# An eight-batch transformer stack on one core: batch loop written out, attentions reordered, key scores issued as a group of their own

## The chip, the cores and the metric

The kernel runs on one core of one Trainium2 chip. The metric is the device time of one execution in microseconds. The runs of the kernel before took 3171.65, 3173.07 and 3177.56 us, so its median is 3173.07 us.

## The reference, cut to what matters

Eight sequences ("batches") of 512 tokens by 128 channels pass through four blocks in a row:

```python
x = layernorm(x + attn_A(x))      # 16 heads of 8, rope, causal
x = layernorm(x + ffn_L0(x))      # two local layers, see below
x = layernorm(x + attn_C(x))      # 16 heads of 8, no mask; attn_C itself returns x + ...
x = layernorm(x + block_D(x))     # x + causal attn on conv(layernorm(x)); then x + experts
```

The second block is two layers of an attention within windows of 64 (8 heads of 64, xpos rotation), each followed by a gated feed-forward of 341 columns. The experts are four feed-forwards of 512 columns, all computed for every token, of which an argmax picks one. Batches do not depend on each other. Within one batch everything does, in this order: attention A, local layer 0, local layer 1, attention C, attention D, experts.

## The kernel before, in words

There are 24 large attentions (A, C and D of each of eight batches), each over 16 heads by four tiles of 128 rows, handled in 32 pairs of heads. For one pair the kernel does two passes. **Scores** (`scores`, L492) are taken queries by keys, only so that VectorE can take the row maximum (`maximum`, L1198, the reduction is L1203). **Key scores** (`keys`, L519) are taken keys by queries, with the maximum already inside, so that ScalarE can take the exponential at once (L911), and TensorE then weighs the values (`weigh`, L529, matmul L539). A and D are causal, so a mask is first written into the bank by a matmul with the identity (`score_masks`, L481, matmul L490; `key_masks`, L510, matmul L517). C has no mask. The scores run 11 pairs ahead of the key scores (`LEAD` = 22 units), and the last 11 steps of one attention already take the first scores of the next (`nxt`). Where an attention starts without that, it is "alone": its projections (`pa`), its transposes (`kq`) and its first 11 score pairs (`lead`) come first, after the previous attention has ended.

One step of the attention's `loop` (L594) before the change: wait for the previous exponential, masks of the key scores; then wait for the previous maximum, masks of the scores, the two key matmuls, the two score matmuls. The key matmuls use the 32-row groups of heads h and h+1, the score matmuls those of the other two heads:

```python
                    key_masks(S, p)
                    if X:
                        yield
                        ...
                        score_masks(X, m)
                    keys(S, p)
                    if X:
                        scores(X, m)
                    yield
```

The other work: `local_layer` (L669) and `local_ffn` (L789) are the two local layers, here called L; they use two PSUM banks of their own and form one long chain from engine to engine. An expert set (`expert`, L555) is 34 small steps on TensorE; 16 of them (matmuls L571, L573) alternate with ScalarE and VectorE, and all of them use the two banks of the scores, so no score can be taken meanwhile.

Every engine's instructions are a fixed order written out by hand as strings of letters (`TURNS`, L1429). `side_by_side` (L236) reads one letter and issues the next step of the part that the letter names. There are six such strings per engine: three for the start, one for the body of a loop over the batches that runs five times (L310), two for the end. In the loop, waits compare against a register that is worked out per batch. The order of the attentions is

```
A0 | A1 | C0 A2 D0 C1 A3 D1 C2 A4 D2 C3 A5 D3 C4 A6 D4 C5 A7 D5 C6 | D6 C7 | D7
```

where a bar stands before an attention that is alone. The local layers of batch b run beside C(b-1), A(b+1) and D(b-1), and for batch 7 beside D5, C6 and D6. The experts of batches 0 to 4 are spread over the two attentions after D of their batch, those of 5 over C6 and D6, those of 6 over C7 and D7, those of 7 come last by themselves. Weights come in two groups of DMAs; all engines wait for the second group (`loaded`, L302) after A0.

Of the kernel before, what the change touches and what calls it, by code (L numbers as in the profile page):

```python
# [3 lines left out]

# [19 lines left out]
def network_kernel(nc: bass.Bass, ins, consts, out: bass.AP):  # L24
# [6 lines left out]
    with ctx:  # L31
# [41 lines left out]
        one = sb("one", [P, 1])  # L73
# [4 lines left out]
        xa = sb("xa", [P, NT, C])  # L78
# [9 lines left out]
        held = sb("held", [P, 1])  # L88
# [36 lines left out]
        nm = sb("nm", [P, NT, WIN])  # L125
# [3 lines left out]
        l_p = l_c[:, 2:4, :, :].rearrange("p a h d -> p (a h d)").rearrange("p (x n) -> p x n", n=L)  # L129
        l_oT, hidT, gel = l_T[:, 0:4], l_T[:, 0:3], l_T[:, 4:7]  # L130
# [105 lines left out]
        def side_by_side(turns, *runs):  # L236

            for c in turns:
                next(runs[PARTS.index(c)])
            for run in runs:  # L240
                assert next(run, None) is None

# [4 lines left out]
        def batch_loop(eng, turns, parts):  # L247

            def part(name, *links):
                return parts[name](*links) if name in parts else iter(())
# [11 lines left out]
            def stage(S, prv, nxt, old, after, more=None, base=None):  # L264


                runs = [part("loop", S, nxt, prv, old, more)]
                if prv:
                    runs += [part("pf", prv, after, base), part("kq", S, 6, 8, prv, (prv, "res", 1))]
                    after = (S, "kq", 8)  # L270
                if nxt:
                    runs.append(part("pa", nxt, S, after))
                    after = (nxt, "qkv", 4)
                runs.append(part("pg", S, 0, prv or old, after))
                after = (S, "ctx", 1)
                if nxt:
                    runs.append(part("kq", nxt, 0, 4, S, after))
                    after = (nxt, "kq", 4)
                runs.append(part("pg", S, 1, prv or old, after))
                after = (S, "ctx", 2)  # L280
                if nxt:
                    runs.append(part("kq", nxt, 4, 6, S, after))
                    after = (nxt, "kq", 6)
                runs.append(part("pg", S, 2, prv or old, after))
                if not nxt:
                    runs += [part("tail", S), part("pf", S, (S, "ctx", 3), base)]
                return runs

            def alone(S, old, after):

                return [part("pa", S, old, after), part("kq", S, 0, 4, old, (S, "qkv", 4)),
                        part("kq", S, 4, 6, old, (S, "kq", 4)), part("kq", S, 6, 8, old, (S, "kq", 6)), part("lead", S, old)]

            def layers(b, prv):
                return [part("local", b, 0, prv), part("ffn", b, 0), part("local", b, 1, None), part("ffn", b, 1)]

            def experts(b):
                return [part("mstart", b), part("picks", b), part("mend", b)]

            A0, A1, C0 = (0, "A"), (1, "A"), (0, "C")  # L300
            side_by_side(turns[0], *alone(A0, None, None), *stage(A0, None, None, None, (A0, "kq", 8)))
            eng.wait_ge(loaded, 16 * n_loads["rest"])  # L302
            side_by_side(turns[1], *alone(A1, A0, (A0, "res", 1)),
                         *stage(A1, None, None, A0, (A1, "kq", 8), None, (0, 1)), part("base", 0, None), *layers(0, None))
            side_by_side(turns[2], *alone(C0, A1, (A1, "res", 1)),
                         *stage(C0, None, (2, "A"), A1, (C0, "kq", 8)),
                         *stage((2, "A"), C0, (0, "D"), None, (C0, "ctx", 3)),
                         part("base", 1, C0), *layers(1, 0))

            with eng.Fori(0, B - 3) as b:  # L310
                D_, C_, A, D1 = (b, "D"), (b + 1, "C"), (b + 3, "A"), (b + 1, "D")
                more = spread(b, (9, 31), (0, 29))
                side_by_side(turns[3], *stage(D_, (b + 2, "A"), C_, None, ((b + 2, "A"), "ctx", 3), None, (b + 1, 1)),
                             *stage(C_, D_, A, None, (D_, "ctx", 3), more[0]),
                             *stage(A, C_, D1, None, (C_, "ctx", 3), more[1]),
                             *experts(b), part("base", b + 2, C_), *layers(b + 2, b + 1))
            b = B - 3
            D_, C_, D1, C2, D2 = (b, "D"), (b + 1, "C"), (b + 1, "D"), (b + 2, "C"), (b + 2, "D")
            m5, m6 = spread(b, (9, 31), (0, 29)), spread(b + 1, (9, 31), (0, 29))
            side_by_side(turns[4], *stage(D_, (b + 2, "A"), C_, None, ((b + 2, "A"), "ctx", 3), None, (b + 1, 1)),  # L320
                         *stage(C_, D_, None, None, (D_, "ctx", 3), m5[0]),
                         *alone(D1, C_, (C_, "res", 1)), *stage(D1, None, C2, C_, (D1, "kq", 8), m5[1]),
                         *stage(C2, D1, None, None, (D1, "ctx", 3), m6[0]),
                         *alone(D2, C2, (C2, "res", 1)), *stage(D2, None, None, C2, (D2, "kq", 8), m6[1]),
                         *experts(b), *experts(b + 1), part("base", b + 2, C_), *layers(b + 2, b + 1))
            last = spread(b + 2, (0, 21))[0]
            side_by_side(turns[5], part("steps", [last[p] for p in sorted(last)]), *experts(b + 2))
# [4 lines left out]
        def _(sp):  # L332
# [15 lines left out]
            def load_x(b):  # L348
                sp.dma_start(xin[:, :, :], x_of(ins["L0_attn_x"][bass.ds(b, 1)])).then_inc(sem("L", "x"), 16)

            def store(b):
                sp.wait_ge(*at("S", "y", b, 1))
                sp.dma_start(x_of(out[bass.ds(b, 1)]), yo[:, :, :]).then_inc(sem("S", "stored"), 16)

            def shift_values(b, l):
# [3 lines left out]
                sp.dma_start(l_v2[WIN:P, 1:NT], l_v[WIN:P, 0:NT - 1]).then_inc(sem(s, "v2"), 16)  # L359

# [44 lines left out]
            def next_x(b):  # L405
                sp.wait_ge(*at("A", "used", b, 1))
                load_x(b + 1)

            next_x(0)
            shift_values(0, 0)  # L410
            shift_values(0, 1)
            next_x(1)
            shift_values(1, 0)
            shift_values(1, 1)
            with sp.Fori(0, B - 3) as b:
                next_x(b + 2)
                shift_values(b + 2, 0)
                shift_values(b + 2, 1)
                store(b)
            shift_values(B - 1, 0)  # L420
            shift_values(B - 1, 1)
            store(B - 3)
            store(B - 2)
            store(B - 1)
            sp.wait_ge(*at("S", "stored", B, 16))

        @block.tensor
        def _(pe):  # L430
# [156 lines left out]
            def steps(todo):  # L587
                free = None
                for x in todo:
                    if free:  # L590
                        pe.wait_ge(*free)
                    free = yield from expert(x)

            def loop(S, nxt, prv, old, more):  # L594
                free = None
                for p in range(PAIRS):
# [6 lines left out]
                    key_masks(S, p)  # L603
                    if X:
                        yield
# [50 lines left out]
            def pf(S, after, base=None):  # L656
# [12 lines left out]
            def local_layer(b, l, prv):  # L669
                s = str(l)  # L670
                if l == 0:
                    pe.wait_ge(*at("A", "done", b, 1))
                    if prv is not None:
                        pe.wait_ge(*at("1", "out", prv, 1))
                else:
                    pe.wait_ge(*at("0", "out", b, 1))
                transpose4(xa if l == 0 else l_m, bank(LO)).then_inc(sem(s, "xT_ps"), 1)
# [147 lines left out]
            batch_loop(pe, TURNS["pe"], dict(steps=steps, pa=pa, kq=kq, lead=lead, loop=loop, tail=tail, pg=pg, pf=pf, local=local_layer, ffn=local_ffn))  # L825
# [3 lines left out]
        def _(act):  # L829
# [64 lines left out]
            def steps(todo):  # L894
# [38 lines left out]
            def pf(S, after, base=None):  # L933
# [5 lines left out]
            def local_layer(b, l, prv):  # L939
# [48 lines left out]
            batch_loop(act, TURNS["act"], dict(steps=steps, pa=pa, kq=kq, lead=lead, loop=loop, tail=tail, pf=pf, local=local_layer, ffn=local_ffn))  # L988
# [3 lines left out]
        def _(pool):  # L992

            nc.gpsimd.memset(m_half[:, :], -0.5).then_inc(sem("S", "stored"), 16)
            nc.gpsimd.memset(one[:, :], 1.0)
# [7 lines left out]
            nc.gpsimd.memset(nm[:, :, :], 0.0)  # L1003
# [15 lines left out]
            def pf(S, after, base=None):  # L1019
# [4 lines left out]
            def local_layer(b, l, prv):  # L1024
# [26 lines left out]
            def base(b, prv):  # L1051
                pool.wait_ge(*at("A", "done", b, 1))
                if prv:
                    pool.wait_ge(*on(prv, "res", 1))
# [509 lines left out]
```

## Time and profile before

| what | value |
|---|---|
| median of three runs | 3173.07 us |
| profiled execution, its own time | 3180.95 us |
| span of the profiled execution, first to last instruction | 3179.1 us |
| TensorE matmul busy | 2587.8 us, 81% of the span |
| TensorE weight load, VectorE, ScalarE, GpSimd busy | 46%, 57%, 44%, 17% |
| mean granted TensorE clock | 0.908 |

The profiled execution is 7.9 us above the median. A busy TensorE is counted from the start of a matmul to its modelled end, so two matmuls that run at the same time count once. The page's chain of work that ended last lies on TensorE for 48%, on "issue" for 25%, on VectorE for 15% and on ScalarE for 8%.

### The profile page before, as it was taken

To read this page: it belongs to the slowest core of one execution; us is meant where nothing else is said; L and a number is where in the kernel's file an instruction comes from. 1 tells how busy PE (TensorE), PEld (TensorE's weight loads), DVE (VectorE), ACT (ScalarE), POOL (GpSimd) and SP (SyncE) were. 2 spreads that over 40 slices of the span, in tenths; PEclk is the share of its full clock that TensorE was granted. 3 is DMA by queue.
4 is the path that set the end of the run, shared out by engine and by line. 5 is a ranking of instruction groups with operands and counts; after the bars stand their busy time and mean duration, and the time that the engine had idled before them with its cause. 6 is when DMAs were issued, how large, how long until landed. Compare 5 with 4: busy or idle time off the path is not lost.

```text
span 3179.1 us, 55115 instructions
## 1 busy us (share of the span) xinstructions
PE 2587.8 (81%) x21198; PEld 1451.2 (46%) x21312; DVE 1810.2 (57%) x3636; ACT 1412.9 (44%) x2105; POOL 552.4 (17%) x346
## 2 busy tenths in 40 slices
PE   4788578778889888988898888988898887876675
PEld 2344334444555444544555454644454445432343
DVE  3263275637665766566665767577666655453433
ACT  1334145435554546455544555454545552433221
POOL 0031230403040303012120304030302121000000
PEclk9578889989999999999999999999998998867679
DMA  4000000000000000000000000000000000000000
GB/s 119 4 13 1 16 12 1 13 1 16 1 13 1 11 11 4 10 9 13 1 13 9 13 1 13 5 17 2 13 1 4 13 1 13 1 4 1 1 4 4
DMA packets 24097, 32.10 MB, mean 10 GB/s; under 512 B 6242, under 2 KB 20492, under 8 KB 22796
## 3 DMA queue, kind: packets, MB, share of 16 engines
q1 hardware_dynamic: 23820, 28.30, 3.6%
q8 instruction: 187, 3.06, 0.4%
q14 instruction: 90, 0.74, 0.1%
HBM read 11.28 MB, written 2.10 MB: 4 GB/s over the span
## 4 chain that ended last, share of the span: by engine, by line
PE 48%; issue 25%; DVE 15%; ACT 8%; POOL 3%; SPq 0%; DMA 0%; DVEq 0%; ACTq 0%; POOLq 0%
PE ps L525 7%; PE ps L539 7%; DVE stack L1203 6%; ACT prob L911 4%; PE ps L693 3%; PE ps L571 3%; PE ps L580 2%; PE ps L490 2%; PE ps L475 2%; PE ps L573 2%; PE ps L718 2%; PE ps L761 2%; PE ps L517 2%; PE ps L459 2%; PE ps L498 1%
## 5 line engine op out<-in xcount | busy, mean ns | idle before, releaser
L1203 DVE TENSOR_REDUCE stack<-ps 128x2 fp32r<-128x1024 f32 (+3 forms) x768 | 734.7, 957 | 623.0 <-PE ps L498 610.3
L911 ACT ACTIVATE prob<-ps 128x1024 f32<-128x1024 f32 (+3 forms) x768 | 623.5, 812 | 823.8 <-PE ps L525 821.4
L1012 POOL TENSOR_TENSOR rstd<-mv,m_half 128x4 f32<-128x4 f32 x64 | 64.6, 1009 | 2120.7 <-DVE mv L1112 2120.7
L525 PE MATMUL ps<-QM,KT 32*128 32x512 f32 (+3 forms) x1536 | 362.2, 467 | 71.3 <-DVE stack L1203 51.6
L498 PE MATMUL ps<-KT,QT 24*128 24x512 f32 (+3 forms) x1536 | 363.8, 470 | 1.4 <-DVE stack L1203 1.3
L525 PEld LDWEIGHTS ps<-QM,KT 32*128 32x128 f32 x1536 | 152.9, 194 | 216.5 <-issue 104.8
L1031 POOL TENSOR_TENSOR l_c<-l_c,l_T 128x512 f32<-128x512 f32 x128 | 165.3, 1298 | 396.1 <-DVE l_T L1314 395.3
L517 PE MATMUL ps<-mask_h,ident_h 128*128 128x128 bf16 x1024 | 150.3, 231 | 99.1 <-ACT prob L911 79.2
L693 PE MATMUL ps<-lw_qkv,xsT 128*128 128x512 f32 x384 | 211.0, 650 | 17.0 <-DVE l_T L1314 11.6
L517 PEld LDWEIGHTS ps<-mask_h,ident_h 128*128 128x128 bf16 x1024 | 82.2, 100 | 294.1 <-issue 231.2
L490 PE MATMUL ps<-mask_h,ident_h 128*128 128x128 bf16 x1024 | 152.0, 233 | 74.3 <-DVE stack L1203 32.1
L1218 DVE SCALAR_TENSOR_TENSOR eact<-eact,ps 128x512 f32<-128x512 f32 x128 | 88.1, 688 | 190.7 <-ACT eact L892 188.8
L1035 POOL TENSOR_TENSOR ssum<-ssum,m_half 128x16 f32<-128x16 f32 x64 | 188.2, 2940 | 41.7 <-DVE ssum L1324 38.8
L571 PE MATMUL ps<-yo,e_wv 128*128 128x512 f32 x256 | 152.3, 679 | 41.5 <-DVE stack L1203 22.2
L892 ACT ACTIVATE eact<-ps 128x512 f32<-128x512 f32 x128 | 76.8, 600 | 191.1 <-PE ps L571 191.1
L498 PEld LDWEIGHTS ps<-KT,QT 24*128 24x128 f32 x1536 | 152.1, 195 | 12.5 <-issue 6.9
L475 PE MATMUL ps<-ident,stack 128*128 128x128 f32 x768 | 132.4, 298 | 29.6 <-DVE stack L1185 14.5
L539 PE MATMUL ps<-prob,vaug_C 128*32 128x512 f32 x1024 | 149.4, 658 | 1.2 <-ACT prob L911 1.2
L490 PEld LDWEIGHTS ps<-mask_h,ident_h 128*128 128x128 bf16 x1024 | 79.6, 102 | 143.7 <-DVE stack L1203 62.6
L833 ACT ACTIVATE l_T<-ps 128x512 f32<-128x512 f32 x192 | 109.2, 598 | 71.3 <-PE ps L699 51.9
L580 PE MATMUL ps<-e_pr,eact 128*128 128x128 f32 x1024 | 132.8, 293 | 9.9 <-DVE eact L1223 5.8
L580 PEld LDWEIGHTS ps<-e_pr,eact 128*128 128x128 f32 x1024 | 130.1, 209 | 20.2 <-DVE eact L1223 9.0
(179 smaller groups left out, 4390.1 us busy)
## 6 DMA issues: line engine op xcount, KB each, us to landing
l_v<-l_v SPq DMA_DIRECT2D x16, 520.0 KB, 4.5
l_v<-l_v SPq DMA_DIRECT2D x16, 390.0 KB, 5.8
xin<-in_L_attn_x_dram SPq DMA_DIRECT2D x8, 256.0 KB, 2.8
e_wv<-in_L_ffn_expert_wv_dram SPq DMA_DIRECT2D x1, 2048.0 KB
out_dram<-yo SPq DMA_DIRECT2D x8, 256.0 KB, 2.3
lw_qkv<-in_L_ffn_wqkv_dram SPq DMA_DIRECT2D x1, 1536.0 KB
e_pr<-n_L_ffn_expert_proj_dram SPq DMA_DIRECT2D x4, 256.0 KB
lw<-in_L_ffn_w_dram SPq DMA_DIRECT2D x1, 682.0 KB
```

Of the source, the lines that this page charges most:

```text
L475: last = nc.tensor.transpose(ps[:, PB, t * P:(t + 1) * P], stack_f[:, which, t, g * HG:(g + 1) * HG, :].rearrange("p h s -> p (h s)"), ide ...
L490: nc.tensor.matmul(ps[:, SC + x, i * P:(i + 1) * P], ident_h[:, :], causal_qk, start=True, stop=True)
L498: nc.tensor.matmul(ps[:, SC + x, 0:N], QT[r:r + MSLOT, g, i * P:(i + 1) * P], KT[r:r + MSLOT, g, 0:N], start=(s == "C"), stop=True, skip_g ...
L517: nc.tensor.matmul(ps[:, SK + x, 0:P], ident_h[:, :], causal_kq, start=True, stop=True)
L525: nc.tensor.matmul(ps[:, SK + x, 0:L - q0], KT[r:r + SLOT, g, j * P:(j + 1) * P], QM[r:r + SLOT, g % 2, q0:L], start=(s == "C"), stop=True ...
L539: nc.tensor.matmul(ps[r:r + SLOT, PV, q0:L], v_of(s, j, h), prob[:, slot(n), q0:L], start=(j == 0), stop=True, skip_group_check=True).then ...
L571: nc.tensor.matmul(bank(SC), e_wv[:, e, j * P:(j + 1) * P], hTM, start=True, stop=True).then_inc(sem("M", "g_ps"), 1)
L580: m = nc.tensor.matmul(ps[:, SC, t * P:(t + 1) * P], eact[:, i, t * P:(t + 1) * P], e_pr[:, n, i, :], start=(i == 0), stop=(i == 3))
L693: nc.tensor.matmul(bank(LO + u % 2), xsT[:, t * P:(t + 1) * P], lw_qkv[:, l, p * 512:(p + 1) * 512], start=True, stop=True).then_inc(sem(s ...
L911: nc.scalar.activation(prob[:, slot(n):slot(n) + 2, q0:L], ps[:, SK:SK + 2, 0:L - q0], ACT.Exp, scale=float(HD) ** -0.5).then_inc(sem(s, " ...
L1035: nc.gpsimd.tensor_tensor(ssum[:, t, :], ssum[:, t, :], m_half[:, 0:2 * LH], ALU.pow).then_inc(sem(s, "rn"), 1)
L1203: nc.vector.tensor_reduce(stack[:, 0, i, h:h + 2, MSLOT], ps[:, SC:SC + 2, 0:N], X, ALU.max, negate=True).then_inc(sem(s, "mx"), 1)
```

## The change

The batch loop and the strings per section are gone. `chains` builds five chains of steps (S: loops, leads, experts in gaps; P: projections, transposes, outputs; L: local layers; M: expert norms; X: one addition on GpSimd), and each engine has one string over the whole program that picks the next chain. SyncE has such a string too. Waits compare against constants. The order of the attentions becomes

```
A0 | A1 | A2 | C0 A3 D0 C1 A4 D1 C2 A5 D2 C3 A6 D3 C4 A7 D4 C5 | D5 C6 | D6 C7 | D7
```

The local layers of batch b run beside C(b-1), A(b+2), D(b-1) (batch 0 beside A1 and A2, batch 7 beside C6 and D6). The experts of batches 5, 6 and 7 come as a block in the gaps before D6, before D7 and at the end; the steps of the others stay spread over the two attentions that follow. `xa` has two buffers, `nm` lies in `l_p` and is no longer cleared. The core of the diff:

```diff
+            def others_loaded():
+                eng.wait_ge(loaded, 16 * n_loads["rest"])
+                yield
...
+            def attentions(order, cuts, steps):
+                for i, S in enumerate(order):
+                    before = order[i - 1] if i else None
+                    if i in GAPS:
+                        all_steps(GAPS[i], before)
...
+                    if i == 0 and "ffn" in parts:
+                        for c in "LP":
+                            chain[c].append(others_loaded())
...
+            run = {c: chain_of(*chain[c]) for c in CHAINS}
+            for c in turns:
+                next(run[c])
...
-            with eng.Fori(0, B - 3) as b:
...
             def loop(S, nxt, prv, old, more):
...
                     key_masks(S, p)
+                    keys(S, p)
+                    yield
                     if X:
-                        yield
                         if m == 0:
                             pe.wait_ge(*on(S, "mx", PAIRS))
                         if free:
                             pe.wait_ge(*free)
                             free = None
                         score_masks(X, m)
-                    keys(S, p)
-                    if X:
                         scores(X, m)
-                    yield
+                        yield
...
-            def steps(todo):
-                free = None
+            def steps(todo, before):
+                free = on(before, "mx", PAIRS)
                 for x in todo:
-                    if free:
-                        pe.wait_ge(*free)
+                    pe.wait_ge(*free)
                     free = yield from expert(x)
+                pe.wait_ge(*free)
+                yield
...
+CUTS = [0, 1, 2, 3, 19, 21, 23]
+GAPS = {21: 5, 23: 6, 24: 7}
+PLACES = {b: ((9, 31), (0, 29)) for b in range(B - 1)}
 TURNS = {
...
+    "pe": (
+        "PLPPPPPPSPSPSPSPSPSPSSSSSSSSSSSSSSSSSSSSSSSSSSSSSSSSSSSSPSSSSSSSSSSSSSSSSSSSSSPSSSSSSSSSSSSSSPSSSSSSSPPPPPPLPL"
...
+    "act": (
+        "LPPPPPPPPPSSSSSSSSSSSSSSSSSSSSSSSSSSSSSSSSSSSSSSSPPPLLLLLLLLLLLLLLLLPLPLLPPPPPLLPSLSLSSLSLSSLSSLLSLLSSSSSSLSL"
```

The first step of chain L is the wait for all weights. The strings of ScalarE, VectorE and GpSimd begin with L, that of TensorE has it second.

## Rows read from the trace of the kernel before

**Rows 1.** Stretches cut at ends of attentions: length, busy us of each engine, PEclk, DMA.

```profile
core 0: us, PE busy (x) PEld busy (x) DVE busy (x) ACT busy (x) POOL busy (x), PEclk, DMA share, GB/s
147.00:310.00 163.00, 134.40 (x1064) 74.47 (x1071) 80.15 (x154) 65.14 (x96) 36.56 (x21) 0.81 0.03 7
310.00:416.00 106.00, 64.60 (x578) 40.12 (x583) 36.97 (x91) 23.04 (x34) 30.11 (x18) 0.82 0.05 12
...
2299.20:2422.30 123.10, 109.19 (x1091) 68.12 (x1096) 73.96 (x170) 52.84 (x83) 6.32 (x6) 0.96 0.01 4
...
2617.20:2732.00 114.80, 86.52 (x818) 54.17 (x823) 63.20 (x130) 39.32 (x60) 18.39 (x12) 0.90 0.04 9
2732.00:2829.60 97.60, 76.81 (x445) 38.52 (x443) 48.52 (x83) 34.15 (x56) 1.01 (x1) 0.74 0.01 4
2829.60:2922.30 92.70, 66.79 (x310) 27.81 (x310) 36.77 (x72) 36.45 (x43) 1.01 (x1) 0.78 0.00 0
2922.30:3087.40 165.10, 112.60 (x604) 60.21 (x604) 61.38 (x129) 40.67 (x67) 3.02 (x3) 0.71 0.01 2
3087.40:3179.10 91.70, 53.46 (x204) 28.92 (x204) 35.44 (x92) 10.35 (x17) 2.02 (x2) 0.89 0.01 3
```

**Rows 2.** The same view for one batch of the loop, end of D1 to end of D2.

```profile
1152.20:1493.50 341.30, 299.79 (x2649) 172.75 (x2664) 222.08 (x454) 176.24 (x265) 68.43 (x41) 0.96 0.04 9
```

**Rows 3.** Waits of TensorE over three batches (1152.2 to 2174.3): us, times, longest.

```profile
PE ps L517 <- ACT prob L911: 22.3, 30, 2.1
PE ps L525 <- DVE stack L1203: 15.8, 24, 1.1
PE ps L517 <- issue: 9.7, 3, 3.3
...
PE ps L490 <- DVE stack L1203: 8.2, 18, 0.7
```

**Rows 4.** Timeline of TensorE, masks, key scores and scores together: start, us.

```profile
1006.17 0.28 PE L517 MATMUL ps<-mask_h,ident_h 128*128 128x128 bf16 x2
1006.28 0.28 PE L490 MATMUL ps<-mask_h,ident_h 128*128 128x128 bf16 x2
1006.49 0.33 PE L525 MATMUL ps<-QM,KT 32*128 32x128 f32 x2
...
1243.13 0.50 PE L525 MATMUL ps<-QM,KT 32*128 32x512 f32 x2
1243.14 0.50 PE L498 MATMUL ps<-KT,QT 24*128 24x512 f32 x2
1243.57 1.07 PE L539 MATMUL ps<-prob,vaug_C 128*32 128x512 f32 x8
```

**Rows 5.** Timeline of TensorE, scores alone in D6 and key scores alone in C7.

```profile
2678.31 0.50 PE L498 MATMUL ps<-KT,QT 24*128 24x512 f32 x2
2678.74 1.15 PE L739 MATMUL ps<-l_v,l_c 128*64 128x65 f32 x32
...
2680.52 0.33 PE L498 MATMUL ps<-KT,QT 24*128 24x128 f32 x2
2680.77 0.66 PE L505 MATMUL ps<-ident,stack 128*128 128x128 f32 x4
...
2907.25 0.49 PE L525 MATMUL ps<-QM,KT 32*128 32x512 f32 x2 [0.65 <-ACT prob L911]
2907.68 1.07 PE L539 MATMUL ps<-prob,vaug_C 128*32 128x512 f32 x8
2908.96 0.50 PE L525 MATMUL ps<-QM,KT 32*128 32x512 f32 x2 [0.22 <-ACT prob L911]
```

**Rows 6.** Line 310, the loop over batches, on TensorE's sequencer: min/median/max ns.

```profile
L310 PEldq COMPARE_BRANCH  x5: 83/4764/5033, 1039.9 to 2401.7; - x5
```

**Rows 7.** Stretch of 1 us in which the weight loads end.

```profile
44.00:45.00 1.00, 1.00 (x6) 0.86 (x6) 0.43 (x1) 0.00 (x0) 0.00 (x0) 1.00 0.27 63
```

**Rows 8.** Timeline, ScalarE's first instruction (the first step of A0).

```profile
22.57 1.28 ACT L833 ACT_TABLE_LOAD   x1 [22.57 <-PE ps L436]
```

More of the change, by code:

```diff
@@ L3 @@
 from contextlib import ExitStack
+from itertools import chain as chain_of
 B, L, C = 8, 512, 128
@@ L285, in stage @@
                 if not nxt:
-                    runs += [part("tail", S), part("pf", S, (S, "ctx", 3), base)]
-                return runs
+                    part("tail", S)
+                    part("pf", S, (S, "ctx", 3))
             def alone(S, old, after):
[L291 to L295, printed above, removed]
@@ L326, in batch_loop @@
-            last = spread(b + 2, (0, 21))[0]
-            side_by_side(turns[5], part("steps", [last[p] for p in sorted(last)]), *experts(b + 2))
+                part("pa", S, old, after)
+                part("kq", S, 0, 4, old, (S, "qkv", 4))
+                part("kq", S, 4, 6, old, (S, "kq", 4))
+                part("kq", S, 6, 8, old, (S, "kq", 6))
+                part("lead", S, old)
+            def attentions(order, cuts, steps):
[3 more added lines that the diff above has]
+                        all_steps(GAPS[i], before)
+                    nxt = order[i + 1] if i + 1 < len(order) and i + 1 not in cuts else None
+                    if i in cuts:
+                        alone(S, before, (before, "res", 1) if before else None)
+                        stage(S, None, nxt, before, (S, "kq", 8), steps.get(S))
+                    else:
+                        stage(S, before, nxt, None, (before, "ctx", 3), steps.get(S))
+                    if i == 0 and "ffn" in parts:
+                        for c in "LP":
+                            chain[c].append(others_loaded())
@@ new lines, in all_steps @@
+            def all_steps(b, before):
+                table = spread(b, (0, 21))[0]
+                part("steps", [table[p] for p in sorted(table)], before)
+            steps = {}
+            for b in range(B):
+                if b in GAPS.values():
+                    continue
+                i = ORDER.index((b, "D"))
+                for S, table in zip(ORDER[i + 1:i + 3], spread(b, *PLACES[b])):
+                    steps[S] = table
+            attentions(ORDER, CUTS, steps)
+            all_steps(GAPS[len(ORDER)], ORDER[-1])
@@ L329, in network_kernel @@
+            for b in range(B):
+                part("base", b)
+                for l in range(2):
+                    part("local", b, l)
+                    part("ffn", b, l)
+                part("mstart", b)
+                part("picks", b)
+                part("mend", b)
+            run = {c: chain_of(*chain[c]) for c in CHAINS}
+            for c in turns:
+                next(run[c])
+            for c in CHAINS:
+                assert next(run[c], None) is None
         n_loads = {"first": 0, "rest": 0}
@@ L823, in local_ffn @@
                     yield
-            batch_loop(pe, TURNS["pe"], dict(steps=steps, pa=pa, kq=kq, lead=lead, loop=loop, tail=tail, pg=pg, pf=pf, local=local_layer, ffn=local_ffn))
+            chains(pe, TURNS["pe"], dict(steps=steps, pa=pa, kq=kq, lead=lead, loop=loop, tail=tail, pg=pg, pf=pf, local=local_layer, ffn=local_ffn))
         @block.scalar
@@ L986, in local_ffn @@
                     yield
-            batch_loop(act, TURNS["act"], dict(steps=steps, pa=pa, kq=kq, lead=lead, loop=loop, tail=tail, pf=pf, local=local_layer, ffn=local_ffn))
+            chains(act, TURNS["act"], dict(steps=steps, pa=pa, kq=kq, lead=lead, loop=loop, tail=tail, pf=pf, local=local_layer, ffn=local_ffn))
         @block.gpsimd
@@ L1416, in mend @@
                 yield
-            batch_loop(dve, TURNS["dve"], dict(steps=steps, pa=pa, kq=kq, lead=lead, loop=loop, pg=pg, pf=pf, local=local_layer, ffn=local_ffn,
+            chains(dve, TURNS["dve"], dict(steps=steps, pa=pa, kq=kq, lead=lead, loop=loop, pg=pg, pf=pf, local=local_layer, ffn=local_ffn,
                                  mstart=mstart, picks=picks, mend=mend))
```

307 lines of the change are left out of this document (146 added, 161 removed).

## The prediction

> **What bounds the kernel now.** I read the view by stretches first, cut where attentions end: A0 at 147, A1 at 310, C5 at 2299.2, A7 at 2422.3, C6 at 2617.2, D6 at 2829.6, C7 at 2922.3, D7 at 3087.4 [rows 1]. Two regimes stand side by side. In the loop one batch takes 341.3 us, of which TensorE is busy 299.8, at a clock of 0.96 [rows 2]: TensorE is the bound, and 41.5 us per batch are its waits. At both ends the bound is latency: beside the second local layer of batch 0 (310 to 416) TensorE is busy 61% of the time, and from C6's end it idles 28, 21, 26 and 52 us in four stretches, before 91.7 us for the last expert set alone [rows 1]. Then I read whom TensorE waits for. Over three batches, key masks wait 22.3 us for exponentials, key matmuls 15.8 us for row maxima, score masks 8.2 us for the same, and 9.7 us are "issue", three times, once per turn of the loop [rows 3].
>
> **The price of the split.** Here the timeline decides. Two key and two score matmuls of 512 columns start within 10 ns of each other, and the next matmul starts 0.44 us after the first [rows 4]. Two score matmuls alone take 0.43 us to the next start, two key matmuls alone 0.43 us, and two of 128 columns 0.25 us [rows 5]. So four matmuls on four row groups cost what two cost, and a separate group is paid in full. By a straight line between these, 256 and 384 columns take 0.31 and 0.37. A pair of masks takes 0.11 us when another mask follows, and 0.21 when a row-group matmul follows [rows 4], so a split also pays 0.10 for a second such step. For A and D, over eight pairs, the widths of keys (512, 512, 384, 384, 256, 256, 128, 128) and of scores (256, 384, 384, 512, 512, 128, 128, 256) give 0.37 us per pair together, the wider one, and 0.34 + 0.34 apart: with the mask step 0.40 us more for every pair, since masks now always stand between. C has no masks, so its scores still run beside the keys where the written order puts them next to each other. In a typical batch that is so for 12 of the 21 pairs inside C and for 2 of 11 that follow keys of D. A batch then pays 32 x 0.40 beside A, 21 x 0.40 and 9 x 0.34 beside D, 9 x 0.43 and 11 x 0.34 beside C: **32 us of TensorE more**.
>
> What it gives back: keys no longer wait for the maximum, and the score group fills the wait for the exponential. These waits are [rows 3] (22.3 + 15.8 + 8.2) / 3 = 15.4 us per batch; events last 0.5 to 0.7 us and the filler is 0.3 to 0.4, so I take 11 us off. What TensorE does meanwhile is no cover any more, since it is the bound. Bounds: nothing absorbed, +32 per batch; the whole 15.4 and as much again by a better order, 0. Five batch periods lie between the ends of C0 and C5: **5 x (32 - 11) = +105**. A0, A1 and A2, alone, have 21 such pairs each, 25 us in all, where TensorE waits more: **+12** (0 to 25).
>
> **The loop written out.** TensorE's branch takes 4.8 us four times, the fifth falls through at 83 ns [rows 6]. TensorE's visible idle time there is 3.2 us a turn [rows 3], the rest passes beside running matmuls: **-13**. The register steps of the loop's waits go too; no idle time is named after them [rows 3], I take 0. The Trainium skill ("Runtime: NRT & Kernel Launch", Instruction fetch mechanics) says that a taken branch out of the fetched pages stalls until its target is fetched; by that the whole 4.8 us would go, -19, and the sum would be 6 us lower. The row of the idle time is nearer, and I keep it.
>
> **The wait for weights.** `others_loaded` is the first step of ScalarE's, VectorE's and GpSimd's strings and the second of TensorE's. Before, that wait came after A0. The weight DMAs end in the first third of the microsecond from 44 [rows 7], and ScalarE begins A0 at 22.57 [rows 8]. Behind the wait is queued everything: the first copy, the projections, A0. Nothing hides it: **+22** (20 to 24). The DMA order of SyncE's loads is unchanged, and its later loads and stores only move with the attentions.
>
> **Start.** A1 keeps its 163 us beside local layer 0. A2 now stands beside the second layer, where 41 us of TensorE idle time lay, but its own chain of alone steps is like A1's: I give it 150 us in place of the 106 [rows 1], +44, and -13 where C0 to C1 carry fewer steps of local layers: **+31** (10 to 50).
>
> **End.** Before, C5's end to the last instruction takes 880 us [rows 1], with A7 (123) in it. After, A7 lies before D4. C5 carries no scores of a next A, **-20**. Then: D5, alone, with all of layer 6.1, half of 7.0 and 21 expert steps, some 170 us of TensorE at the loop's share of 0.87: 195. C6: 82, against 100, with 5 expert steps instead of 13. D6: set 5 runs in the gap beside its projections, layer 7.1 beside both, 195 against 212. C7: 27 pairs at 1.71 us, the period of keys alone behind the exponential [rows 5], with 17 us of ends: 63 against 93. D7: 31 expert steps first, at 91.7 / 34 each some 70 us with D7's projections beside them, then 11 score pairs, 32 pairs at 1.7 and the output: 150 against 165. Set 7: 92. Sum 777, **-103**. Both together -123 (-160 to -60). The new cuts before A2 and D5 are in these numbers: each is covered by a local layer; without that cover a cut costs D6's bare projections, a good part of the 28 us of idle time after 2617.
>
> `xa`'s second buffer takes a wait off A's output, `nm` without its clearing takes one GpSimd step off the start; both lie beside DMAs or layers and count nothing.
>
> **Sum.** +22 + 12 + 105 - 13 + 31 - 123 = +34 on the span of 3179.1. The profiled execution lies 8 us above the median; I add the difference to the median 3173: **3207 us**, 1% slower.
>
> **Rivals.** *The idle time takes the split (faster).* Mechanism: TensorE's 41.5 us of waits per batch come from a strict order; with keys free of the maximum the waits shrink by as much as the groups cost. For it: 15.4 us of the waits hang on just these chains. Against it: 32 is twice that. The point is a batch period of 353 us (the other terms sum to -58 with the loop's -13 put to the period, 58 / 5 above 341.3). At 341 the sum is 22 + 31 - 123 - 13 = -83: 3090 us. Chance 0.36. *They cancel:* a period near 353, 3173 us, 0.08. *The end gives less:* the blocks of experts hold the score banks, so that `lead` waits for all 31 steps; if D5, D6 and D7 take 210, 212 and 165 and nothing is absorbed in A0 to A2, the sum is 34 + 47 + 13: 3267. Chance 0.14. The Trainium skill ("TensorEngine Tiling (Array Packing)", Key Properties) says that each change of the tiling mode drains the engine. The trace shows this only ahead of a row-group matmul, 0.10 us, and not behind one: keys before weights and before a full-width matmul both take 0.43. Paid behind the group too, it would add about 7 us per batch and land in this rival. *The change does not split:* if the scores still ran beside the keys across the masks, this would be the first rival; masks and keys already stand one after the other [rows 4].
>
> **Numbers.** The forecast itself has 0.42, with the last rival 0.56 slower; 0.36 faster; 0.08 within 0.2%, about what a measurement of this kernel can tell from no change. The range reaches from the first rival's time to past the last one's: 3088 to 3282.
>
> **What would show it.** Right: ScalarE's first instruction at 44 to 46; L490 between L525 and L498 and the score group 0.25 to 0.43 us long; a batch period of 355 to 365 with TensorE busy above 0.9; no branch; C7 and D7 20 to 40 us shorter together. Wrong: a period below 350, which would mean that the waits gave way to the split, or an end from C5 not shorter than 850.

## The result, and the profile after

The changed kernel takes 3124.4 us (median of four runs, 3117.39 to 3128.64) against 3172.36 for the kernel before: a ratio of 0.9848, with a 95% interval of 0.9819 to 0.9876. It is 1.5% faster. The forecast was 3207 us and slower; the time lies inside the range, on the other side of zero.

The profiled execution has a span of 3126.9 us, 52.2 less than before. TensorE is busy for 2798.2 us, 210 more than before, and idle for 328.7, 263 less. So the price is there, and more idle time than the price is gone. The stretches, cut where the same attentions end (A0, A1, C0, C1, C4, C5, C6, D6, C7, D7), of the kernel after:

```profile
core 0: us, PE busy (x) PEld busy (x) DVE busy (x) ACT busy (x) POOL busy (x), PEclk, DMA share, GB/s
0.00:175.50 175.50, 104.86 (x472) 47.43 (x472) 42.21 (x75) 34.21 (x51) 3.87 (x16) 1.00 0.20 56
175.50:337.30 161.80, 142.75 (x1095) 81.67 (x1102) 91.94 (x177) 66.14 (x104) 57.55 (x32) 0.91 0.04 8
337.30:621.70 284.40, 255.97 (x2123) 142.73 (x2134) 177.03 (x329) 141.96 (x201) 63.99 (x38) 0.95 0.04 9
621.70:938.50 316.80, 306.99 (x2577) 172.64 (x2589) 200.37 (x392) 162.11 (x244) 44.44 (x28) 0.96 0.03 8
938.50:1989.90 1051.40, 1006.60 (x7947) 570.46 (x7992) 676.84 (x1359) 510.39 (x776) 207.26 (x123) 0.95 0.03 8
1989.90:2297.40 307.50, 289.26 (x2389) 163.83 (x2403) 196.17 (x401) 154.41 (x235) 69.33 (x41) 0.98 0.04 8
2297.40:2587.20 289.80, 259.80 (x2120) 149.09 (x2133) 178.57 (x362) 138.25 (x205) 68.68 (x40) 0.95 0.04 8
2587.20:2783.40 196.20, 180.06 (x1364) 105.35 (x1368) 125.44 (x253) 79.86 (x130) 37.21 (x22) 0.96 0.03 7
2783.40:2857.50 74.10, 58.53 (x263) 22.89 (x264) 27.84 (x50) 34.55 (x39) 1.01 (x1) 0.63 0.00 1
2857.50:3033.90 176.40, 138.15 (x661) 67.59 (x659) 70.44 (x151) 44.27 (x73) 3.02 (x3) 0.72 0.01 2
3033.90:3126.90 93.00, 55.19 (x204) 29.42 (x204) 35.30 (x92) 10.33 (x17) 2.01 (x2) 0.87 0.01 3
```

The same view of the kernel before, for the stretches that [rows 1] do not show in these cuts: A1 to C0, C0 to C1, C1 to C4, C4 to C5.

```profile
309.80:576.60 266.80, 196.67 (x1725) 110.89 (x1736) 138.72 (x252) 110.69 (x153) 60.86 (x35) 0.89 0.04 9
576.60:937.40 360.80, 300.84 (x2534) 169.83 (x2546) 221.34 (x446) 175.98 (x267) 97.14 (x56) 0.92 0.04 10
937.40:1961.40 1024.00, 899.28 (x7947) 518.21 (x7992) 666.35 (x1359) 528.84 (x792) 205.31 (x123) 0.97 0.04 9
1961.40:2299.20 337.80, 296.41 (x2649) 171.34 (x2664) 222.04 (x453) 176.31 (x264) 68.45 (x41) 0.97 0.04 9
```

Set beside the forecast, whose terms fall into the same stretches (a period's 21 us less 2.6 for the loop, the 13 us of local layers between C0 and C1, the 20 us of C5):

| stretch | before | after | difference | forecast |
|---|---|---|---|---|
| to the end of A0 | 146.8 | 175.5 | +28.7 | 22 + 4 = +26 |
| A1 | 163.0 | 161.8 | -1.2 | +4 |
| A1 to C0 | 266.8 | 284.4 | +17.6 | 44 + 4 = +48 |
| C0 to C1 | 360.8 | 316.8 | -44.0 | 18 - 13 = +5 |
| C1 to C4, three batches | 1024.0 | 1051.4 | +27.4 | 3 x 18.4 = +55 |
| C4 to C5 | 337.8 | 307.5 | -30.3 | 18 - 20 = -2 |
| C5 to the end | 879.9 | 829.5 | -50.4 | -103 |
| sum | 3179.1 | 3126.9 | -52.2 | +34 (rounded terms: 33) |

So the forecast missed in both directions. It was 80 us too high between A1 and C1, 28 too high in the steady batches, 28 too high before C5, and 53 too low at the end.

The steady batch of the kernel after, three of them from D1's end to D4's, in the row that answers to [rows 2], and whom TensorE waits for there, which answers to [rows 3] (us, times, longest):

```profile
1146.90:2198.90 1052.00, 1006.94 (x7948) 570.54 (x7996) 677.96 (x1360) 510.88 (x775) 207.24 (x123) 0.95 0.03 8
```

```profile
PE ps L489 <- DVE eact L1220: 8.2, 6, 2.2
PE ps L497 <- DVE stack L1200: 6.9, 8, 1.1
PE ps L489 <- DVE stack L1200: 5.6, 9, 1.1
...
PE ps L497 <- DVE eact L1220: 2.7, 3, 0.9
PE ps L524 <- ACT prob L910: 2.7, 3, 1.2
...
PE ps L516 <- ACT prob L910: 2.3, 3, 0.8
```

And the same three batches of the kernel before:

```profile
1152.20:2174.30 1022.10, 897.46 (x7947) 517.57 (x7992) 666.26 (x1361) 528.88 (x793) 205.32 (x123) 0.97 0.04 9
```

A batch takes 1052.0 / 3 = 350.7 us, 335.6 of it busy and 15.0 idle. Before, it was 340.7, with 299.2 busy and 41.5 idle. Of the 22.3 us of key masks (now L516) behind exponentials in [rows 3], 2.3 are left, and the 15.8 us of key matmuls (now L524) behind maxima are gone. The maximum still holds up score masks and scores.

A piece of C2 and A5, TensorE alone, answers to [rows 4]. L516 and L524 are now the masks and matmuls of the key scores, L489 and L497 those of the scores:

```profile
1294.15 0.28 PE L516 MATMUL ps<-mask_h,ident_h 128*128 128x128 bf16 x2
1294.36 0.44 PE L524 MATMUL ps<-QM,KT 32*128 32x384 f32 x2
1294.73 1.12 PE L692 MATMUL ps<-lw_qkv,xsT 128*128 128x512 f32 x2
...
1299.51 0.28 PE L489 MATMUL ps<-mask_h,ident_h 128*128 128x128 bf16 x2
1299.71 0.49 PE L497 MATMUL ps<-KT,QT 24*128 24x512 f32 x2
1300.14 0.85 PE L538 MATMUL ps<-prob,vaug_A 128*32 128x384 f32 x8
```

Key scores and scores are two groups, with steps of a local layer between. From start to next start the first takes 0.37 us for 384 columns, the second 0.43 for 512, and each has its masks, some 0.2 us, ahead: the prices of the forecast. ScalarE's first instruction answers to [rows 8]:

```profile
45.00 1.28 ACT L832 ACT_TABLE_LOAD   x1 [45.00 <-DMA e_pr<-n_L_ffn_expert_proj_dram]
```

### The profile page after: what moved, and what is told of

It is laid out like the page before. It is cut to its first block, busy times and chain, and to the rows that moved or that the text cites. A ratio compares the mean times of both kernels' runs of the same rounds, so it can differ in the third digit from the quotient of the medians.

```text
span 3126.9 us, 51881 instructions
## 1 busy us (share of the span) xinstructions
PE 2798.2 (89%) x21199; PEld 1553.1 (50%) x21312; DVE 1822.2 (58%) x3636; ACT 1376.5 (44%) x2073; POOL 558.4 (18%) x344
## 4 chain that ended last, share of the span: by engine, by line
PE 77%; DVE 11%; issue 5%; ACT 5%; SPq 1%; POOL 0%; DMA 0%; DVEq 0%; POOLq 0%; ACTq 0%
PE ps L538 10%; PE ps L524 9%; PE ps L497 8%; PE ps L692 5%; PE ps L570 3%; PE ps L489 3%; PE ps L579 3%; PE ps L474 3%; PE ps L516 3%; DVE stack L1200 3%; PE ps L811 2%; PE ps L738 2%; ACT prob L910 2%; PE ps L572 2%; PE ps L717 2%
## 5 line engine op out<-in xcount | busy, mean ns | idle before, releaser
L497 PE MATMUL ps<-KT,QT 24*128 24x512 f32 (+3 forms) x1536 | 366.2, 473 | 22.3 <-DVE stack L1200 17.0
L524 PE MATMUL ps<-QM,KT 32*128 32x512 f32 (+3 forms) x1536 | 361.9, 467 | 24.8 <-ACT prob L910 19.7
L524 PEld LDWEIGHTS ps<-QM,KT 32*128 32x128 f32 x1536 | 154.6, 196 | 215.6 <-issue 158.4
L497 PEld LDWEIGHTS ps<-KT,QT 24*128 24x128 f32 x1536 | 152.9, 195 | 142.5 <-issue 50.8
L489 PE MATMUL ps<-mask_h,ident_h 128*128 128x128 bf16 x1024 | 152.4, 233 | 40.2 <-DVE stack L1200 25.5
L516 PEld LDWEIGHTS ps<-mask_h,ident_h 128*128 128x128 bf16 x1024 | 76.6, 100 | 214.4 <-issue 187.6
L570 PE MATMUL ps<-yo,e_wv 128*128 128x512 f32 x256 | 147.8, 661 | 39.4 <-DVE eact L1220 27.5
L516 PE MATMUL ps<-mask_h,ident_h 128*128 128x128 bf16 x1024 | 151.0, 232 | 26.3 <-ACT prob L910 18.2
L538 PE MATMUL ps<-prob,vaug_C 128*32 128x512 f32 x1024 | 157.9, 693 | 2.3 <-ACT prob L910 2.3
L474 PE MATMUL ps<-ident,stack 128*128 128x128 f32 x768 | 131.3, 296 | 15.3 <-DVE stack L1182 12.1
L489 PEld LDWEIGHTS ps<-mask_h,ident_h 128*128 128x128 bf16 x1024 | 71.8, 100 | 146.4 <-issue 67.9
L579 PE MATMUL ps<-e_pr,eact 128*128 128x128 f32 x1024 | 124.4, 278 | 14.5 <-DVE eact L1220 12.1
L572 PE MATMUL ps<-yo,e_wv 128*128 128x512 f32 x256 | 135.1, 610 | 0.0
## 6 DMA issues: line engine op xcount, KB each, us to landing
xin<-in_L_attn_x_dram SPq DMA_DIRECT2D x8, 256.0 KB, 2.9
out_dram<-yo SPq DMA_DIRECT2D x8, 256.0 KB, 2.3
e_pr<-n_L_ffn_expert_proj_dram SPq DMA_DIRECT2D x4, 256.0 KB
```

The lines of the kernel that those rows point to most:

```text
L474: last = nc.tensor.transpose(ps[:, PB, t * P:(t + 1) * P], stack_f[:, which, t, g * HG:(g + 1) * HG, :].rearrange("p h s -> p (h s)"), ide ...
L489: nc.tensor.matmul(ps[:, SC + x, i * P:(i + 1) * P], ident_h[:, :], causal_qk, start=True, stop=True)
L497: nc.tensor.matmul(ps[:, SC + x, 0:N], QT[r:r + MSLOT, g, i * P:(i + 1) * P], KT[r:r + MSLOT, g, 0:N], start=(s == "C"), stop=True, skip_g ...
L516: nc.tensor.matmul(ps[:, SK + x, 0:P], ident_h[:, :], causal_kq, start=True, stop=True)
L524: nc.tensor.matmul(ps[:, SK + x, 0:L - q0], KT[r:r + SLOT, g, j * P:(j + 1) * P], QM[r:r + SLOT, g % 2, q0:L], start=(s == "C"), stop=True ...
L538: nc.tensor.matmul(ps[r:r + SLOT, PV, q0:L], v_of(s, j, h), prob[:, slot(n), q0:L], start=(j == 0), stop=True, skip_group_check=True).then ...
```

## The experiments

Ratios are to runs of the kernel before on the same chip, whose median is 3175.3 us for the first four kernels and 3170.72 for the last three.

**The split alone, in the kernel before.** The loop's step as in the changed kernel, the strings untouched:

```diff
                     key_masks(S, p)
+                    keys(S, p)
+                    yield
                     if X:
-                        yield
...
                         score_masks(X, m)
-                    keys(S, p)
-                    if X:
                         scores(X, m)
-                    yield
+                        yield
```

> The kernel before with nothing but the split of the loop's step, same strings. 'Full price', as forecast: TensorE busy +32 to 36 us per batch, waits 11 us less, a batch of 341.3 + 21 = 362 us and the whole 3172 + 160 = about 3330 us. 'The split feeds the order': the waits shrink by 25 us per batch as they did in the changed kernel, a batch of about 350 us and the whole about 3245 us.

Measured: 3317.24 us, a ratio of 1.0445 (1.0385 to 1.0505). The stretch from C0 to C1, three steady batches, and two waits in the latter (TensorE's list over 1218.1 to 2293.1):

```profile
605.50:980.20 374.70, 328.15 (x2532) 182.99 (x2546) 221.46 (x447) 174.22 (x266) 96.88 (x56) 0.91 0.04 9
1218.10:2293.10 1075.00, 994.42 (x7947) 564.73 (x7992) 666.75 (x1362) 527.56 (x793) 204.61 (x123) 0.95 0.03 8
```

```profile
PE ps L517 <- ACT prob L910: 10.5, 13, 1.3
...
PE ps L525 <- ACT prob L910: 7.0, 13, 0.9
```

A batch takes 358.3 us: 331.5 busy, 32.3 more than before, and 26.9 idle, 14.6 less. The forecast had 32 and 11, and 362. So a group of its own is paid in full and gives back about 45%. A small part of the 32.3 is not the split's: the granted clock is 0.95 in place of 0.97, and the matmuls of the lines that the edit does not touch are busy for 777.9 us in place of 769.3 in the three batches, summed over their lines, some 3 us per batch.

By itself the split costs 142 us, and the rest of the change must have brought about 190, net of what the wait for weights costs. The two profiles say of what kind these are: from the split alone to the changed kernel the span falls by 189 us (3315.7 to 3126.9), 135 of it idle time of TensorE (463.9 to 328.7) and 54 busy time (2851.8 to 2798.2) of as many matmuls.

**Joined again, where nothing stands between.** The changed kernel with key scores and scores beside each other in 368 steps. The key scores go to the scores, so they now stand behind the wait for the maximum:

```diff
+                    joined = p in JOINED.get(S, ())
                     key_masks(S, p)
-                    keys(S, p)
+                    if not joined:
+                        keys(S, p)
                     yield
...
                         score_masks(X, m)
+                        if joined:
+                            keys(S, p)
                         scores(X, m)
```

> Base is the changed kernel (3124 us; busy TensorE 2798, idle 329). Key scores and scores go out together again in the 368 steps where no other chain's step stands between the two; 262 of these have masks between (75 A-A, 47 A-D, 18 C-A, 122 D-D). Theory 'full price' (a separate group is paid in full and TensorE is the bound): 262 x 0.40 = 105 us less TensorE busy, a third of it given back as waits, so about 3055 us. Rival 'the split feeds the order' (the separate group is what fills the waits): busy falls by the same 105, but idle time rises by as much, 3110 to 3140 us, and the idle time of a steady batch goes from 15 back towards 35 us.

Measured: 3112.0 us (3092.25 to 3135.4), a ratio of 0.978 (0.974 to 0.982), so 0.7% below the changed kernel's ratio, with intervals that touch. The profiled execution is the longest of its four, 23 us above their median. Its three steady batches and its largest wait there:

```profile
1133.80:2201.40 1067.60, 994.32 (x7948) 563.63 (x7996) 680.42 (x1360) 512.89 (x775) 206.47 (x123) 0.93 0.03 8
```

```profile
PE ps L524 <- DVE stack L1204: 13.7, 13, 1.6
```

TensorE's busy time over the whole span falls from 2798.2 to 2719.4, by 79, and its idle time rises from 328.7 to 414.2, by 85. Key scores wait for a maximum again (13.7 us in 13 cases), which they had stopped doing. A steady batch has 24.4 us of idle time, where the rival said towards 35. On the medians 12 us stay of the 79, by the ratios 22. This is nearer to the rival: joined so, the price goes and the waits open. The run does not tell the joining apart from the later place of the key scores.

**Joined also across steps of the local layers.** The same edit with 534 steps in the table.

> As the last, and also joined where only steps of the local layers stand between: 534 steps, 369 of them with masks. 'Full price': 105 + 107 x 0.40 + 35 x 0.43 + 24 x 0.34 = 171 us less busy, 3124 - 114 = about 3010 us. 'The split feeds the order': 3110 us or more, since here the maximum's wait also stands ahead of the key scores across a foreign step.

Measured: 3195.44 us, a ratio of 1.0066 (1.0037 to 1.0095), above the kernel before.

```profile
1157.60:2254.70 1097.10, 983.26 (x7949) 557.35 (x7996) 677.00 (x1361) 508.68 (x775) 207.21 (x123) 0.92 0.03 7
```

```profile
PE ps L504 <- ACT prob L914: 18.9, 23, 1.1
PE ps L516 <- ACT prob L914: 15.5, 15, 1.2
```

A batch is 365.7 us with 37.9 idle, where the changed kernel has 15.0, for 7.9 us less busy time. The two largest waits of the three batches are for exponentials, not for the maximum that the expectation named: exponentials, in turn, wait 370.9 us for key scores in the three batches, 274.0 in the changed kernel. So the run shows what it costs to move the key scores back. That the scores as a step of their own fill the waits is not shown by it; the last experiment joins the other way round.

**The wait for weights put back behind A0.** The step leaves chain L, and the strings lose their first L:

```diff
-                        for c in "LP":
-                            chain[c].append(others_loaded())
+                        chain["P"].append(others_loaded())
...
-        "LPPPPPPPPPSSSS"
+        "PPPPPPPPPSSSS"
```

> The changed kernel with the wait for all weights after A0, as before. If the wait is worth its place in the start: ScalarE's first instruction at 22.5 in place of 45.0 and 3124 - 22 = 3102 us. Rival (A0 runs slower beside the arriving weights, as before, where it took 124 us at a clock of 0.74): part of the 22 us comes back inside A0, or local layer 0 waits for weights, 3112 to 3124 us.

Measured: 3098.97 us, a ratio of 0.9783 (0.974 to 0.9825), 25 us below the changed kernel by the medians and 21 by the ratios. A0, from ScalarE's first instruction at 22.5 to its end:

```profile
22.50:153.20 130.70, 104.10 (x470) 46.80 (x468) 38.21 (x62) 34.24 (x51) 0.00 (x0) 1.00 0.14 42
```

A0 takes 130.7 us beside the arriving weights and 130.5 without them, so nothing is given back: the wait cost what it delayed.

**The loop written out, alone.** In the kernel before:

```diff
-            with eng.Fori(0, B - 3) as b:
+            for b in range(B - 3):
```

> The kernel before with the batch loop written out and nothing else: same strings, waits against constants. By the forecast's term: no branch, four visible idle pieces of 3.2 us go, 3172 - 13 = 3159 us (-0.4%); the branch row's whole duration would be -19 us (-0.6%). Rival: the register steps of the waits cost TensorE in every step too, and the steady batch gets shorter by more than 3.2 us, a whole time of 3140 us or less. Rival on the other side: five times the code has to be loaded and the time does not fall.

Measured: 3186.07 us (12 runs), a ratio of 1.0037 (1.0014 to 1.0059). It is no gain; it is slightly slower. Three steady batches, whose row in the kernel before stands above (1152.20 to 2174.30):

```profile
1157.90:2178.60 1020.70, 902.69 (x7947) 522.13 (x7992) 665.96 (x1360) 526.44 (x790) 205.31 (x123) 0.96 0.03 8
```

The place of the old branch between two of them, in the written-out kernel:

```profile
1390.93 0.27 PE L517 MATMUL ps<-mask_h,ident_h 128*128 128x128 bf16 x2 [0.88 <-ACT prob L911]
...
1392.46 1.11 DVE L1118 TENSOR_SCALAR xb<-xb,mv,rstd 128x128 f32<-128x128 f32 x4 [1.12 <-POOL rstd L1012]
1393.49 0.68 DVE L1203 TENSOR_REDUCE stack<-ps 128x2 fp32r<-128x512 f32 x1
1394.23 0.39 PE L490 MATMUL ps<-mask_h,ident_h 128*128 128x128 bf16 x2 [3.03 <-DVE stack L1203]
```

And the same place in the kernel before:

```profile
1386.32 0.28 PE L517 MATMUL ps<-mask_h,ident_h 128*128 128x128 bf16 x2 [3.27 <-issue]
...
1389.66 0.39 PE L517 MATMUL ps<-mask_h,ident_h 128*128 128x128 bf16 x2 [2.00 <-ACT prob L911]
1390.40 0.40 PE L490 MATMUL ps<-mask_h,ident_h 128*128 128x128 bf16 x2 [0.35 <-DVE stack L1203]
```

The branch lay beside VectorE's layer norm, which stands in VectorE's string ahead of the next row maximum. With the branch gone TensorE comes earlier and stands 3.03 us in front of that maximum instead. What is left of the gain can be read: from the last key scores ahead of the branch to the second ones behind it, 8.9 us became 6.8. A cost of the loop that the forecast had not named is in it: behind the branch ScalarE loads its table again, 1.28 us ahead of the exponential (42 such loads on its line, 38 without the loop).

Over the three batches TensorE's idle time falls from 124.6 to 118.0 us, 2.2 per batch. But its busy time for as many matmuls rises from 897.5 to 902.7, beside a granted clock of 0.96 in place of 0.97, and that takes most of it back. The two profiles as a whole say the same: 4.9 us less idle, 10.9 more busy. The largest single piece lies outside the loop, between A1 and C0, where the profile has 5.9 us more, 5.6 of them busy time of the same 1725 matmuls at 0.86 in place of 0.89. Why the clock comes out lower is not shown.

**The second layer taken away from A2.** In the changed kernel, the 60 local-layer steps of TensorE that run beside A2, and those of the other engines with them, moved behind A2's last step (on GpSimd, A2's norm moved ahead of the layer's last steps). TensorE's string from there on:

```diff
-PLLPPPLLLLPLLPLLSPLSLSPLSPLSPLSLPSLSPLLSPL
+PPPPPPSPSSPSPSPSPSSPSPSSSSSSSSSSSSSSSSSSSS
...
-SSSLSSLLSSSLSLSLSLSSSLPSLSSLSSSLSLLSSPSLSSLSLLSSLSLSPLLPLP
+LLLLLLLLLLLLLLLLLLLLLLLLLLLLLLLLLLLLLLLLLLLLLLLLLLLLLLLL
```

> The changed kernel with the 61 steps of the local layers that run beside A2 put behind A2 on every engine, so that A2 runs alone and these steps run alone, as the second layer of batch 0 did before. If attention and layer fill each other's waits: A2 alone takes about 125 us like A0, the steps about 100 us (106 us in the rows of before), 225 in place of 135.5, and the whole 3124 + 90 = about 3214 us, with TensorE busy unchanged within 20 us and idle time up by 70 or more. Rival, the forecast's reading (A2's own chain of steps keeps most of its length beside the layer, 150 of 163): the stretch grows by less than 60 us.

Measured: 3257.85 us, a ratio of 1.0235 (1.0186 to 1.0284). A2, then the layer's steps with C0, and A2 and C0 in the changed kernel:

```profile
330.30:461.60 131.30, 104.48 (x476) 47.26 (x475) 42.63 (x81) 33.53 (x51) 1.84 (x2) 0.52 0.00 1
461.60:727.00 265.40, 209.03 (x1649) 121.11 (x1660) 137.30 (x250) 104.67 (x146) 62.05 (x36) 0.83 0.04 9
...
337.30:472.80 135.50, 120.24 (x1051) 69.33 (x1056) 73.97 (x155) 61.36 (x90) 28.99 (x18) 0.94 0.04 10
472.80:621.70 148.90, 135.73 (x1073) 73.40 (x1078) 103.06 (x174) 80.60 (x111) 35.00 (x21) 0.95 0.04 8
```

A2 alone takes 131.3 us. With the layer beside it, in the changed kernel, it took 135.5 (472.8 - 337.3): the layer's steps cost 4 us there. Behind A2 they lengthen C0's stretch from 148.9 to 265.4, by 116.5. Together that is 112 us more in these two stretches.

Only half of it is waits. TensorE's busy time in the two stretches rises from 256.0 to 313.5 us for as many matmuls, by 57.5, and its idle time by 54.8; over the whole span it is 82 busy and 53 idle. The expectation had busy time unchanged within 20 us and the idle time up by 70 or more, so its mechanism is half of the cause. The other half goes with the granted clock, 0.52 and 0.83 in place of 0.94 and 0.95: the key scores of A2 take 0.63 us at the median, where beside the layer they took 0.41. The 26 us that the profile has from C5 on stand beside a lower granted clock (0.82 from C5 to the end, 0.87 there in the changed kernel) and are not put down to the edit.

**Joined where the maximum is ready.** The kernel with the late wait, and scores back beside the key scores, in their first step, where the trace of the changed kernel shows the maximum done:

```diff
+EARLY = {
+    (0, 'A'): (3, 5, 6, 7, 11, 13, 14, 15, 19),
...
+                    early = p in EARLY.get(S, ())
                     key_masks(S, p)
+                    if early:
+                        score_masks(X, m)
                     keys(S, p)
+                    if early:
+                        scores(X, m)
                     yield
...
-                        score_masks(X, m)
-                        scores(X, m)
+                        if not early:
+                            score_masks(X, m)
+                            scores(X, m)
                         yield
```

> The changed kernel with the wait for the weights after A0 (3099 us by the run before), and the scores back beside the key scores in 211 steps, chosen from the trace of the changed kernel: those where the maximum that the scores wait for had ended over 0.1 us before the key scores began, without an expert step between. 'Full price': 211 x 0.40 = 84 us less TensorE busy, with few new waits, so 3099 - 60 to 84 = 3015 to 3040 us. Rival (the steps of the other chains that stood between are what covers the waits, and a step less there opens them): idle time rises by over half of it and the time stays above 3060 us.

Measured: 3049.71 us (six runs, 3043.7 to 3059.48), a ratio of 0.9609 (0.9578 to 0.964). It beats both kernels: 3.9% below the one before, 1.6% by the medians and 1.8% by the ratios below the run with the late wait alone.

```profile
0.00:3045.80 3045.80, 2714.23 (x21199) 1510.67 (x21312) 1818.34 (x3636) 1376.16 (x2073) 558.33 (x344) 0.92 0.04 10
```

TensorE's busy time falls from 2779.5 us in the run with the late wait to 2714.2, by 65, and its idle time rises from 311.5 to 331.6, by 20. The time lies between the two theories, nearer to the first: a third of what the joining takes off goes back into waits, where moving the key scores back lost most of it.

## Why the prediction failed, step by step

**The price of the split** was right. Forecast: 32 us of TensorE per batch, 11 given back. Measured, with nothing else changed: 32.3 and 14.6, and a batch of 358.3 us against 362. The Trainium skill ("TensorEngine Tiling (Array Packing)", Key Properties) has the engine drained at each change of the tiling mode; I had put 7 us per batch on that, were it also paid behind a group. Busy time came out at the forecast without it and the batch 4 us below, so this case shows no such price.

**The wait for weights** was right: +22, measured 22.4 at ScalarE's first instruction and 21 to 25 when it was put back.

**The loop written out** was wrong, -13. The step took the idle time in front of an instruction as what its removal is worth and named nothing that would be late next. VectorE's norm was late next, so 2.2 us of idle time went and not 3.2; and it took busy time as fixed, which came out longer at a lower clock. The batch stayed as long as it was (340.2 us against 340.7). The rule of the Trainium skill ("Runtime: NRT & Kernel Launch", Instruction fetch mechanics), a stall at a taken branch, agrees with the 4.8 us of [rows 6]; the -19 that I had worked out beside it did not come, any more than the -13.

**The waits of the steady batch** were under-sized. Of 41.5 us I let 11 go, with 3 for the loop; 26.5 went, while busy time rose by 36.4, not 32. The split by itself takes 14.6 of the waits, the rest of the change the other 12. The forecast looked only at the 15.4 us of its two chains and let the others stand. With steps of other chains now placed between the two groups, waits that have nothing to do with scores shrink too; putting the key scores back behind the maximum in 534 steps brings 23 of the 26.5 back. A batch is 350.7 us, where 359.7 was forecast, and lies just below the 353 of the first rival's point. That rival had the sign and the mechanism, and a period that was too short: 341.

**The start** is the step that failed most, +31 with the splits' 4 and a period's 18: +53 forecast, -26 measured between A1 and C1. Its "150 in place of the 106" took A2 beside a layer to be as long as A1 beside one. A2 alone is 131.3 us and beside the layer 135.5: the layer lies in its waits, and the clock is 0.94 where A2 alone has 0.52, so that A2's own matmuls get shorter (key scores with a median of 0.41 us for 0.63). The larger part is C0 to C1. There the kernel before idles 60.0 us (360.8 - 300.8), the split alone leaves 46.6 (374.7 - 328.2), and the changed kernel 9.8. I had carried these waits over and moved only 13 us of work. That the new order fills them is what the rows show; which part of it does (A taken three ahead, the finer steps, or one string instead of six) was not taken apart, and stays open.

**The end** was too optimistic: C5 to the end gave 50 us, not 103, and only C4 to C5 gave more (30 in place of 2). D6 came as forecast (196.2 for 195). D5 took 207.2 for 195, C7 74.1 for 63, D7 176.4 for 150. In D7 the last expert matmul of its block, the first and last key score and the stretch between these two say where:

```profile
L579 PE MATMUL ps<-e_pr,eact x128: 275/275/348, 2867.3 to 2926.4; 128*128 128x128 f32 x128
...
L524 PE MATMUL ps<-QM,KT x64: 321/630/792, 2946.7 to 3025.8; 32*128 32x512 f32 x16, 32*128 32x384 f32 x16, 32*128 32x256 f32 x16, 32*128 32x128 f32 x16
...
2946.70:3026.40 79.70, 71.67 (x355) 29.11 (x354) 20.25 (x28) 25.45 (x38) 0.00 (x0) 0.52 0.00 0
```

The experts end at 2926.4, 69 us into the stretch, as the forecast's "some 70". That was luck: 31 steps at its 91.7 / 34 are 84 us. Then the 32 pairs take 3025.8 - 2946.7 = 79 us, 2.47 each and not 1.7. The price of a pair was mis-sized twice. It came from C7, where TensorE waits for the exponential between key scores without masks or scores beside them, with matmuls of 0.50 us for 512 columns [rows 5]. Here a pair has masks, and 21 of the 32 have scores and their masks too, the granted clock is 0.52, close to the lower of the levels of 1.2 and 2.4 GHz, and 512 columns take 0.79. TensorE is busy for 71.7 of the 79.7 us, 2.24 per pair: it is the bound there, not the exponential. (The 0.72 of the whole stretch is a mean with the experts' block, which ran at 1.00.) The third rival had named D5 to D7. Its reason, that the first scores wait for the whole block, is so (the first one starts at 2928.2), but the loss is not there.

So the misses of 80, 28 and 28 us outweighed the 53 at the end. That the time still lies inside the range is owed to misses in both directions. Faster had a chance of 0.36; the likeliest case was the wrong one. Of the signs that the prediction set up, 45.00 for ScalarE and the separate groups came true, the period of 355 to 365 and the 20 to 40 us from C7 and D7 together (74.1 + 176.4 against 257.8, 7 us less) did not. Neither of its two signs of being wrong showed it: the period is just above 350, and the end from C5, 829.5, is below 850.

## What to carry to other kernels

Price an edit and its order apart: the same split cost 142 us in one order and went with a gain of 48 in another, and only running it alone showed which did what. Where TensorE idles in many small waits of many kinds, a rewritten order that lays independent steps between them can take most of them, so bound such a term by the whole idle time of the stretch, not by the two waits that the edit touches. Do not take TensorE's busy time as fixed: of the 189 us between the split alone and the changed kernel 54 were busy time of as many matmuls, and the layer taken away from A2 cost as much in busy time as in waits. And once an order is good, ask the trace where a separate step is no longer needed: merging 211 steps whose input was already there won as much again (49 us by the medians) as the change had (48).

## What was not expected of the hardware

In these traces the granted clock says nothing ahead of its first fall. In the kernel before it reads 1.00 (2.4 GHz) from the start to 76 us, and in that time two pairs of the same score matmuls take different times:

```profile
55.34 0.79 PE L498 MATMUL ps<-KT,QT 24*128 24x512 f32 x2
...
73.18 0.50 PE L498 MATMUL ps<-KT,QT 24*128 24x512 f32 x2
```

From the first fall on, the figure and the lengths agree without an exception. Of the pairs of 512-column scores and key scores in the changed kernel that lie wholly at one level, all 644 at 1.00 take 0.39 to 0.51 us and all 101 at 0.50 (1.2 GHz) take 0.62 to 0.80; in the kernel before the same holds for 672 and 80. So the 1.00 that stands beside A0 in the changed kernel, whose first fall comes after 192 us, is no measurement: its 512-column matmuls take 0.79 us, as in A2 alone (0.52) and in the pairs of D7 (0.52), and A0 alone and A2 alone both take 131 us. At the start of a trace, read the clock from the matmuls' own lengths.
